# Attention block and plan block joined in one, with the last two pairs' router work moved

### What does this kernel compute?

```python
h = tok(x); h = concatenate([h, txt], axis=1)                 # (16, 164, 128)
h = h + attn(layernorm(h))       # 8 heads; per row: top 25 of 164 scores, softmax over them
z = layernorm(h)
logits = z @ Wr; top_w, top_i = top_k(softmax(logits), 6)     # 64 experts
gate = top_w / sum(top_w), at top_i, else 0
shared = sum_{e<2} swiglu(z, sWg[e], sWu[e], sWd[e])
routed = sum_{e<64} swiglu(z, Wg[e], Wu[e], Wd[e]) * gate[:, e]
out = h + shared + routed + z
```

### What was edited?

The plan block is gone; its work stands behind the loop of the attention block on each engine. Memory: `q_exp` and the transposed probabilities `pT` lie in the space of `w_d`, whose expert part is loaded once all scores and all attention products are done; the plan's scratch lies in `work` and `scores`, its PSUM tiles in attention's banks. In pair 7's groups all 18 scatters of pair 5 go out, by tables of their own. Pair 6's transposes, projection, logits, sums, choice, picking and marks are put one group ahead, into pair 7's groups 5 and 6; marks, places, gates and add_base of pairs 6 and 7 are DVE's. Pair 6 has a record tile, an index tile and a semaphore of its own (`rec_b`, `rows_b`, `sent_b`), pair 7 uses the first ones. The residual, the bias and the first half of the last output projection are multiplied ahead of the last probabilities. The tile counts come from three small instructions (scale, add 2^23, subtract it). The shared experts of pair 0 stand around the table's making, those of pairs 1 and 2 behind it.

```diff
-SCATTERED = 10
+LAST_EARLIER = {3: (0, 3), 4: (5, 8), 5: (8, 12), 6: (14, 18), 0: (10, 13), 1: (15, 18)}
+LAST_FRONT = {4: (3, 5), 6: (12, 14), 1: (13, 15)}
@@ attention, block.sync
+                sp.wait_ge(s_done, GROUPS * PAIRS)
+                sp.wait_ge(o_done, 2 * PAIRS)
+                for lo in range(0, NE, 11):
+                    hi = min(lo + 11, NE)
+                    sp.dma_start(v["w_d"][:, lo:hi, :], a["w_d"][:, lo:hi, :]).then_inc(v["wd_in"], 16)
@@ block.tensor, body
+                        if g == 6 and last:
+                            router.project(pe, i - 1, b_q)
...
+                        if g == 5 and last:
+                            router.transposes(pe, i - 1, b_q)
@@ block.tensor, behind the loop
+                router.rank(pe, PAIRS - 2, b_q)
                 prob_transposes(GROUPS - 2, GROUPS * PAIRS - 2)
-                router.project(pe, PAIRS - 2, b_q)
+                pe.wait_ge(o_ready, 4 * PAIRS - 2)
+                attend(PAIRS - 1, 1, 0)
+                pe.wait_ge(s_ready, GROUPS * PAIRS)
+                for u in range(2):
+                    o = b_scores[u][:, 0:D]
+                    pe.matmul(o, ident[:, :], h_text[:, 2 * PAIRS - 2 + u, :], start=True, stop=False)
+                    pe.matmul(o, ones[0:1, :], rows[0:1, :], start=False, stop=False)
+                    if u == 0:
+                        pe.matmul(o, oT_t[:, 0, :], wo[:, :], start=False, stop=True).then_inc(y_last, 1)
...
                 prob_transposes(GROUPS - 1, GROUPS * PAIRS - 1)
                 attend(PAIRS - 1, 1, 1)
-                out_projection(PAIRS - 1)
+                pe.wait_ge(o_ready, 4 * PAIRS)
+                pe.matmul(b_scores[1][:, 0:D], oT_t[:, 1, :], wo[:, :], start=False, stop=True).then_inc(y_last, 1)
+                pe.matmul(o, oT_p[:, :], wo[:, :], start=False, stop=True).then_inc(y_last, 1)
+                router.transposes(pe, PAIRS - 1, b_q)
+                router.project(pe, PAIRS - 1, b_q)
+                router.rank(pe, PAIRS - 1, b_q)
...
+                shared.gates_up(pe, 0)
...
+                shared.down(pe, 0)
+                for k in range(1, EARLY):
+                    shared.products(pe, k)
@@ block.scalar, body
+                        if g == 6 and last:
+                            router.take_xT(act, i - 1, b_q)
                         if not (first and g == 0):
                             sum_kept((g - 1) % GROUPS, G - 1)
+                        if g == 6 and last:
+                            router.take_logits(act, i - 1, b_q)
...
+                        if g == 6 and last:
+                            router.record(act, i - 1, rec_b, None)
+                            router.sums(act, i - 1)
@@ block.scalar, behind the loop
+                router.exponentials(act, PAIRS - 2)
                 sum_kept(GROUPS - 1, GROUPS * PAIRS - 1)
...
+                take_last_y(0)
                 take_pt(PAIRS - 1, GROUPS - 1, GROUPS * PAIRS - 1)
                 take_o(PAIRS - 1, 1)
-                take_y(PAIRS - 1)
+                take_last_y(1)
+                take_last_y(2)
+                router.normalize(act, PAIRS - 1)
+                router.take_xT(act, PAIRS - 1, b_q)
+                router.record(act, PAIRS - 1, router.rec, PAIRS - 2)
+                router.take_logits(act, PAIRS - 1, b_q)
+                router.sums(act, PAIRS - 1)
+                router.exponentials(act, PAIRS - 1)
@@ block.gpsimd, behind the loop
+                other = dict(rec=rec_b, rows=rows_b, sent=sent_b)
+                router.shifts(po, PAIRS - 2)
                 shifts(GROUPS - 1, GROUPS * PAIRS - 1)
+                router.scatter(po, PAIRS - 2, 0, 2, **other)
                 probabilities(GROUPS - 1, GROUPS * PAIRS - 1)
-                router.scatter(po, PAIRS - 3, SCATTERED, 3 * KE)
-                router.shifts(po, PAIRS - 2)
-                router.marks(po, PAIRS - 2)
-                router.gates(po, PAIRS - 2)
-                router.places(po, PAIRS - 2)
+                router.scatter(po, PAIRS - 2, 2, 9, **other)
+                router.deviation(po, PAIRS - 1)
+                router.scatter(po, PAIRS - 2, 9, 3 * KE, **other)
+                router.scatter(po, PAIRS - 1, 0, 3 * KE)
+                po.wait_ge(sent_b, 16 * 3 * KE)
+                po.wait_ge(router.sent, 16 * 3 * KE * (PAIRS - 1))
@@ block.vector, body
+                            if g == 6 and rnd == 1 and last:
+                                router.choose(ve, i - 1)
+                            if g == 6 and rnd == 2 and last:
+                                router.pick(ve, i - 1)
...
+                        if g == 6 and last:
+                            ve.wait_ge(router.gate_ready, 3 * (PAIRS - 2))
+                            router.marks(ve, i - 1)
@@ block.vector, behind the loop
                 router.ranks(ve, PAIRS - 2, b_q)
+                router.places(ve, PAIRS - 2, rows_b, None)
+                router.gates(ve, PAIRS - 2, rec_b, None)
+                router.add_base(ve, PAIRS - 2)
...
+                router.places(ve, PAIRS - 1, router.rows_i, PAIRS - 2)
+                router.gates(ve, PAIRS - 1, router.rec, PAIRS - 2)
...
-                step(ve.tensor_reduce(n_tiles[:, :], over[:, :, :], AX.X, ALU.add))
+                step(ve.tensor_scalar(n_tiles[:, :], counts[:, :], 1.0 / P, 0.5 - 0.5 / P, ALU.mult, ALU.add))
+                step(ve.tensor_scalar(n_tiles[:, :], n_tiles[:, :], ROUND, None, ALU.add))
+                step(ve.tensor_scalar(n_tiles[:, :], n_tiles[:, :], -ROUND, None, ALU.add))
...
+                shared.hidden(ve, 0)
...
+                shared.add(ve, 0)
+                for k in range(1, EARLY):
+                    shared.hidden(ve, k)
+                    shared.add(ve, k)
+                router.add_base(ve, PAIRS - 1)
```

More of the change, by code:

```diff
@@ L55 @@
 BIG = float(2 ** 20)
+ROUND = float(2 ** 23)
 TW = 88
@@ L574, in _ @@
+                o = b_scores[2][0:2 * NP_, 0:D]
+                for u in range(2):
+                    sel = ident[0:NP_, 0:2 * NP_] if u == 0 else shift36[:, :]
+                    pe.matmul(o, sel, h_patch[:, 2 * PAIRS - 2 + u, :], start=(u == 0), stop=False)
+                pe.matmul(o, ones[0:1, 0:2 * NP_], rows[0:1, :], start=False, stop=False)
                 prob_transposes(GROUPS - 1, GROUPS * PAIRS - 1)
-                pe.wait_ge(o_ready, 4 * PAIRS - 2)
-                pe.sem_inc(marker, 1)
@@ new lines, in _ @@
+                router.rank(pe, PAIRS - 1, b_q)
+                pe.wait_ge(v["shared_in"], 16)
+                pe.wait_ge(v["weights_in"], 96)
+                pe.wait_ge(router.carried, 3 * PAIRS)
+                pe.matmul(b_cnt[:, 0:NE], ones_sq[:, :], carry[:, 0, :], start=True, stop=True).then_inc(cnt_done, 1)
+                shared.gates_up(pe, 0)
+                pe.wait_ge(cols_ready, 1)
+                for j in range(2):
+                    pe.matmul(b_tab[0:1, j, :], row[:, j:j + 1], ident[:, :], start=True, stop=True)
+                    last = pe.matmul(b_tab[0:1, 2 + j, :], expert[:, j:j + 1], ident[:, :], start=True, stop=True)
@@ L782, in body @@
                             router.deviation(po, i - 1)
-                        if g in IN_FRONT and has(i, back):
-                            router.scatter(po, i - back, *IN_FRONT[g])
+                        front, behind = (LAST_FRONT, LAST_EARLIER) if last else (IN_FRONT, EARLIER)
+                        if g in front and has(i, back):
+                            router.scatter(po, i - back, *front[g])
                         if not (first and g == 0):
@@ L788, in body @@
                             router.shifts(po, i - 2)
-                        if g in EARLIER and has(i, back):
-                            router.scatter(po, i - back, *EARLIER[g])
+                        if g in behind and has(i, back):
+                            router.scatter(po, i - back, *behind[g])
                         if not (first and g == 0):
@@ L795, in body @@
                         if g == 2 and has(i, 2):
-                            router.gates(po, i - 2)
-                        if g == 6 and has(i, 1):
+                            router.gates(po, i - 2, router.rec, i - 2)
+                        if g == 6 and has(i, 1) and not last:
                             router.add_base(po, i - 1)
@@ new lines, in by_expert @@
+                def by_expert(t):
+                    return t[:, :].rearrange("p (j a) -> p j a", a=1).broadcast_to([P, 2, NE])
+                for t, m in PARTS:
+                    ve.wait_ge(y_ready, 2 * (PAIRS - 1) + t + 1)
+                    counted = router.statistics(ve, PAIRS - 1, then, (t, m))
+                router.aggregates(ve, PAIRS - 1, counted, dve)
+                router.choose(ve, PAIRS - 1)
+                router.pick(ve, PAIRS - 1)
+                router.marks(ve, PAIRS - 1)
@@ new lines, in _ @@
+                for j in range(2):
```

(7 more changed lines are left out.)

319 lines of the change are left out of this document (131 added, 188 removed).

### What did one profiled run look like?

One profiled execution on the slowest core, in us unless ns is written; L12 is line 12 of the kernel. 1 busy time (PEld: TensorE's weight loads), 2 busy tenths in 40 slices (PEclk: granted clock), 3 DMA queues, 4 the chain that ended last, 5 costly groups with the idle time before them and its releaser, 6 DMA issues. The chain is left out here.

```text
span 830.5 us, 16793 instructions
## 1 busy us (share of the span) xinstructions
PE 500.5 (60%) x3126; PEld 406.2 (49%) x3127; DVE 604.4 (73%) x3121; ACT 439.9 (53%) x1463; POOL 509.9 (61%) x643
## 2 busy tenths in 40 slices
PE   7065676776657557575654453378777777876072
PEld 4044554554545345454432242267676666775041
DVE  2949999999999998999993025176666666666078
ACT  1046768877887777877674230155554454454010
POOL 1023324478786886878767377267777777777353
PEclk9666767756886677787665575698999999899597
DMA  5089700001010110101001161244454444443185
GB/s 189 0 356 246 132 2 1 2 28 39 20 39 26 38 35 19 38 21 43 26 30 39 64 229 61 75 123 129 125 142 121 139 135 115 134 136 91 32 271 180
DMA packets 59243, 76.24 MB, mean 92 GB/s; under 512 B 11545, under 2 KB 48802, under 8 KB 58306
## 3 DMA queue, kind: packets, MB, share of 16 engines
q1 hardware_dynamic: 42304, 49.38, 21.4%
q0 software_dynamic: 12096, 24.37, 8.6%
q10 hardware_dynamic: 4802, 2.06, 0.9%
HBM read 43.76 MB, written 32.01 MB: 91 GB/s over the span
## 5 line engine op out<-in xcount | busy, mean ns | idle before, releaser
L1458 POOL DMA_INDIRECT results<-y,dest x186 | 179.5, 965 | 73.6 <-issue 47.3
L995 POOL DMA_INDIRECT dispatch<-rec,rows_i x144 | 141.3, 982 | 45.8 <-issue 45.6
L465 PE MATMUL b_pt<-ident,e_all 128*82 128x128 f32 x168 | 60.5, 372 | 146.3 <-POOL e_all L770 146.3
L1485 PE MATMUL b_gu<-xT,w_now 128*128 128x128 f32 x744 | 108.1, 293 | 14.5 <-DVE w_now L1573 12.7
L1535 ACT ACTIVATE y<-b_y,rec 128x128 f32<-128x128 f32 x186 | 58.4, 368 | 98.7 <-PE b_y L1495 70.1
L465 PEld LDWEIGHTS b_pt<-ident,e_all 128*82 128x82 f32 x168 | 26.6, 158 | 170.0 <-issue 163.6
L1485 PEld LDWEIGHTS b_gu<-xT,w_now 128*128 128x128 f32 x744 | 99.1, 207 | 17.0 <-issue 13.0
L851 DVE MATCH_REPLACE8 work<-top,work 128x164 f32<-128x164 f32 x336 | 101.5, 310 | 0.0
L770 POOL TENSOR_TENSOR e_all<-e_all,work 128x492 f32<-128x492 f32 x56 | 68.9, 1230 | 42.0 <-ACT e_all L662 41.4
L1589 DVE SCALAR_TENSOR_TENSOR chosen<-rec,before 128x64 f32<-128x64 f32 x186 | 40.7, 228 | 68.2 <-issue 45.5
L1495 PE MATMUL b_y<-w_d,hid 128*128 x372 | 65.8, 303 | 35.8 <-DVE hid L1578 27.0
(11 more groups left out here) (240 smaller groups left out, 1261.5 us busy)
## 6 DMA issues: line engine op xcount, KB each, us to landing
rec<-dispatch SPq DMA_DIRECT2D x186, 96.5 KB
w_gu<-in_w_gu SPq DMA_DIRECT2D x6, 1408.0 KB, 13.9
dispatch<-zeros SPq DMA_DIRECT2D x1, 6176.0 KB, 52.6
got<-results SPq DMA_DIRECT2D x8, 768.0 KB
w_d<-in_w_d SPq DMA_DIRECT2D x6, 704.0 KB, 8.6
results<-y,dest POOLq DMA_INDIRECT x186
dispatch<-rec,rows_i POOLq DMA_INDIRECT x144
patches<-in_patches SPq DMA_DIRECT2D x6, 288.0 KB, 5.9
```

Source lines behind the costliest of these rows:

```text
L465: pe.transpose(b_pt[0:HK, 0, t, :], pr[:, 0:HK], ident[:, :])
L995: po.indirect_dma_start(self.dispatch, bass.IndirectOffsetOnAxis(self.rows_i[0:m, t, k:k + 1], 0), self.rec[0:m, t, :], None).then_inc(sel ...
L1458: po.indirect_dma_start(results, bass.IndirectOffsetOnAxis(dest[:, j, t:t + 1], 0), y[:, j, t, :], None).then_inc(stored[j], 16)
L1485: last = pe.matmul(b_gu[j % 3][:, half, t, :], w_now[:, j % 3, t, half * D:(half + 1) * D], xT[:, j, t, :], start=True, stop=True)
```

### How fast was the old version?

| | before |
|---|---|
| median of 3 runs | 831.25 us (829.74 to 834.56) |
| the profiled execution | 832.3 us, span 830.5 us |
| PE, DVE, ACT, POOL busy | 500.5, 604.4, 439.9, 509.9 us |
| scatters to dispatch, L995, POOL | 144, 141.3 us busy, 982 ns each |
| scatters of results, L1458, POOL | 186, 179.5 us busy, 965 ns each |
| down weights, L1258 | 6 DMAs of 704.0 KB, 8.6 us to landing |

### What did the forecast say?

POOL's in-order queue of scatters was taken to bound the stretch before the expert stage. Following it moved the first expert load from 531.70 to 510.0, a 21.7 us gain: span 808.8, median 809.6, forecast 810, range 806 to 816.

### Did it help?

The edit saved 2.4% of the run time.

The changed kernel takes 811.0 us (median of 4 runs, 807.82 to 812.85) where the kernel before took 830.8 beside it. The ratio is 0.9756 [0.9728, 0.9784]; between the medians lie 19.8 us. The profiled execution took 812.85 us with a span of 811.0; it is the slowest of the four. The forecast was 810 (806 to 816), faster.

What follows compares the result with a forecast made beforehand.

Steps and rivals of the forecast that it cites:

- Step 1: Last pair's groups 3 to 6: eight more scatters add 10.1 us, less 1.5 idle; group 5's probabilities end at 451.4.
- The logits' wait: DVE in its last group waits 4 to 5 us for pair 6's logits, hidden behind ACT's exponentials.
- Step 2: Seam: pair 6's record and first two scatters, to 457.0; group 6's probabilities, to 458.3; seven scatters, to 467.1.
- Step 3: Pair 7's chain: nine scatters end at 481.2, its record meets them at 481.6 without a break; 18 scatters take 22.4 us.
- rival (a): A break opens in POOL's train or the shared part ends last: 1 to 5 us, 811 to 815; chance 0.20.
- The harm from the new additions: Residual additions on DVE could hold POOL's scatters, each by at most 0.3 us; under 2 us for six.
- Step 4: End: last scatter at 504.0, the same 5.97 us to the experts' first load at 510.0, a gain of 21.7 us.
- the cover: DVE's shared-expert additions and residual end at 504 to 507, covering POOL's last landing at 505.4 in the warm case.
- the warm case: Shared experts at full clock, 4.96 us a pair; the landing is covered, where the cold case costs 1.6 us.
- (b): Scatters put ahead harm the last groups more than hidden: 5 to 9 us, 815 to 819; chance 0.08.
- (c): Scatters slow each other in a longer train: 44 x 0.59 = 26 us, 836, slower than before; chance 0.02.
- (d): Pair 7's record still waits until pair 6's scatters have landed: about 12 us of break, 822; chance 0.04.

Runs made afterwards that it cites:

- the ten MAX8: Changed kernel with ten extra MAX8 on DVE, results unused, ahead of its last replacements; 810.12 us, ratio 0.9764.
- The run with the 21 steps: Changed kernel with the comparison against 21 steps and its reduction in place of the three small tile-count instructions; 811.90 us, ratio 0.9765.
- the runs with one record: Changed kernel with pairs 6 and 7 sharing record, indices and semaphore: 817.03 us; the same with the down weights' load held back: 813.03 us.
- the run with one record and the late load: Changed kernel with pairs 6 and 7 sharing one record, and the load of `w_d` behind pair 7's counts; 813.03 us, ratio 0.977.

### Why was the prediction right?

Measured times less 420.61, the prediction's less 419.41, both so many us behind the places of pair 5:

```
                                  forecast  measured
probabilities of group 5 end         32.0      31.5
DVE's last replacement ends          29.6      29.3
POOL's shift of the last group       34.7      34.2
seven scatters end                   47.7      47.5
deviation of pair 7 ends             49.6      49.9
pair 6's last nine scatters end      61.8      61.4
pair 7's first scatter               62.2      62.8
last scatter ends                    84.6      85.1
first load of the experts            90.6      91.2
```

**What bounds it.** POOL's queue was the right one to follow. POOL held for 9.2 us more made the end 9.18 later, 2.7 us of additions put back on it, which filled 1.0 of idle time, made it 1.67 later, and taking its vector work off made it 5.09 earlier, while a DVE later by 2.33 cost nothing. No run puts the block's end back by itself; the wait put on POOL stands in for it.

**Step 1** held: 8 x 1.267 us less the idle. The logits' wait is 4.25 us, in the 4 to 5 named. That DVE ends late and hidden is shown by the ten MAX8 (slack of 2.3 or more; 3 was forecast).

**Step 2** held within 0.5 us at each row, by two small errors that cancel: a gap of 0.79 us ahead of the first scatter (0.6 taken), and a shift that came 0.5 sooner.

**Step 3** missed in one term, small and named as rival (a). I had "no break to speak of", 0.4 us; it is 1.38. Pair 7's record chain and its first scatter took 12.95 us from the deviation's end (470.48 to 483.43, 12.6 forecast), and the nine scatters beside it 11.57 (470.48 to 482.05, 12.2 forecast), as the gap ahead of them is 0.50 and not 0.8, and the later scatters are 1.23 to 1.25 apart and not 1.267. The deviation also waited 0.58 us for the statistics, behind PE's products; the run with these in PE's idle time took that back. The train without the comparison took 22.30 (22.4 forecast). The harm from the new additions, under 2 us for six, did not come, but not because it does not exist: none of the six stood at the start of a scatter. Where they do, in five of the runs above, one scatter is 0.1 to 0.2 us longer, inside the 0.3 that I had allowed for each. I had also read one scatter as standing beside the comparison; two did, and the one that had begun first was not held (0.99 at 502.76).

**Step 4** held: 6.03 us from the last scatter to the first load (5.97). Of the cover, one term was mis-sized. I had pair 0's shared experts end near 493, +73.6; their last addition ends at 495.88, +75.3. Their down products ran at the low of the two clock levels (1.2 GHz) and took 2.77 us, against 1.57 for the next pair's; that is 1.2 of the 1.7. Clock level (third last column) of the kernel after, by stretch:

```profile
488.00:492.00 4.00, 2.42 (x10) 1.39 (x11) 2.75 (x8) 0.00 (x0) 3.09 (x4) 0.54 0.22 74
492.00:495.00 3.00, 3.00 (x15) 2.91 (x14) 0.64 (x2) 0.00 (x0) 2.08 (x4) 0.50 0.19 66
495.00:500.00 5.00, 3.84 (x22) 2.83 (x22) 1.61 (x4) 0.89 (x2) 3.78 (x5) 0.98 0.23 79
```

The next two pairs then took 4.92 us each, as in the warm case (4.96). So DVE ended at 506.34, in the forecast's 504 to 507 and 0.8 ahead of the landing. The run with the 21 steps overran this cover by 0.7 and did not pay for it, so it is a little wider than I reckoned.

**The rivals.** (a) came true by 1 us of its 1 to 5. (b) did not: the ten MAX8 show slack left. (c) is excluded in this kernel, whose 36 scatters are as far apart as before. (d) is excluded, since pair 7's first scatter comes 1.4 us behind pair 6's last; but in the runs with one record that break was 3.6, not the 12 that I had put on it, as pair 7's other router steps go on beside the train either way.

**The size.** 21.7 us forecast, 21.14 on the scale: 0.5 is the break and the deviation's wait less what other terms gave. The span came out 2.2 us over the sum (811.0 against 808.8): these 0.56, the 1.20 by which this execution was already late at the places of pair 5, and 0.44 of a longer expert stage. The median of 811.0 lies 1.4 above the 809.6 of the sum.

What I read wrong were parts, not the whole. The scatters ahead bring nothing by themselves (I had expected a gain). The kernel with one record is 6.8 us longer and not 3.0, of which 2.2 are the wait that I had in mind and 5.3 a stall that stays unexplained.

### What carries over to other kernels?

Find the queue that works in order and sets the stage's length, and write its rows down one after the other; then, as here, each microsecond of idle or of foreign work in it is a microsecond of the end. An edit that fills its idle time is worth nothing while a chain beside it comes last: the new tables brought 0.1 us alone, and 4.8 beside router steps that come a group earlier.

### What did the runs show of the hardware?

A scatter of 128 rows occupies POOL's queue for 1.22 to 1.28 us from start to start, the first of each row 1.30 to 1.42, all through the two trains of the kernel after. In the run with one record it is as short beside the load of `w_d` at a mean of 416 GB/s (472.02 to 473.27 us: 1.25). Beside the load the landing is later, though. In the kernel after, where SP issues the load from 465.78, the seven scatters of pair 6 from 455.80 to 464.65 took 2.4 to 2.8 us from issue to landing, and the next five, up to 473.66, 6.1 to 7.1. POOL's rows don't show it, and nothing waits for these five. Without a load beside it the data landed 1.5 us behind the row's end: in the run with one record and the late load, the last scatter of pair 6 ends at 483.01 and the indices that wait for it are written from 484.52.

```profile
482.09 0.92 POOL L1184 DMA_INDIRECT dispatch<-rec,rows_i  x1 [0.30 <-issue]
```

```profile
484.52 0.24 DVE L1340 TENSOR_SCALAR rows_i<-rows_f 128x16 int32<-128x16 f32 x2 [5.70 <-DMA dispatch<-rec,rows_i]
```

The Trainium skill says the same of such rows, that their end is the descriptors' and not the data's ("Perfetto Trace Analysis", section "DMA Instruction — SWDGE (GPSIMD)"). That the trace agrees, these 1.5 us show.

Two things I had not expected and can't explain. One is the stall of 3.5 to 5.6 us in both kernels with one record. The other: from the last scatter's end to the first load of the experts it is 4.8 us in these two (+93.09 to +97.91, +90.92 to +95.75) and 5.9 to 6.1 in the others, the kernel before among them, which has one record too. And the four runs of the kernel after, 812.85, 812.26, 809.75 and 807.82 us, go with the granted clock, 0.770, 0.773, 0.779 and 0.784: a spread of 5 us, a quarter of what the change brought.
